# A CIN tower with an embedding lookup: a later first table load, an earlier layer 0, zero-padded dense rows and a split last copy

## The diff under test

Five things are changed. ScalarE's queue issues its table load (piece 0, 256 KB) only once GpSimd's three index rows are made. In `LATER` the multiplies, the layer 0 matmuls from the fifth on and the steps on `x1` are put earlier: the last layer 0 matmul of a chunk is put after bank (3, 4) instead of (3, 6), `x1_lo` after (3, 5) instead of (3, 7), its sum after (3, 7) instead of (3, 9). The 16 dense rows and the matching 16 rows of the first top weight are padded with zeros to 128 rows on the host, so that these matmuls contract over 128 rows. The four `warm` matmuls ahead of the last contraction are gone. The last copy of `g_ps` to `g_sb` is made in two halves, and the last layer's first 20 matmuls wait only for the first.

```diff
 LATER = Plan({(1, 5): (LEFT,)},
-             {(0, 0): (0,), (0, 5): (1,), (1, 0): (2,), (1, 5): (3,), (2, 0): (4,), (2, 5): (5,), (3, 0): (6,)},
-             {(0, 6): (0,), (1, 0): (1,), (1, 6): (2,), (2, 0): (3,), (2, 6): (4,), (3, 0): (5,), (3, 6): (6,)},
-             (3, 6), (3, 7), (3, 9))
+             {(0, 0): (0,), (0, 5): (1,), (0, 9): (2,), (1, 4): (3,), (1, 9): (4,), (2, 4): (5,), (2, 8): (6,)},
+             {(0, 6): (0,), (1, 0): (1,), (1, 6): (2,), (2, 0): (3,), (2, 5): (4,), (2, 9): (5,), (3, 4): (6,)},
+             (3, 4), (3, 5), (3, 7))
...
-WARM = (4, 2)
+WARM = 4
...
-        wt1d_sb = sb("wt1d_sb", [D, M1])
-        dense_sb = sb("dense_sb", [D, BT])
+        wt1d_sb = sb("wt1d_sb", [128, M1])
+        dense_sb = sb("dense_sb", [128, BT])
...
         @block.scalar
         def _(act):
 
+            act.wait_ge(index_made, 3)
             load_tables(act, 0)
...
             keep_g(NT - 2)
-            keep_g(NT - 1)
+            act.wait_ge(g_made, NT)
+            g_last = g_ps[:, 0:FS * SB].rearrange("k (j b) -> k j b", b=SB)
+            for j0, j1 in ((0, FS // 2), (FS // 2, FS)):
+                nc.scalar.activation(g_sb[:, j0:j1, SB * (NT - 1):], g_last[:, j0:j1, :], ACT.Copy).then_inc(g_kept, 1)
...
             wait_read(ends[TURN])
-            warm(WARM[1], z3_ps)
             last(*which)
             contract(NT - 1)
             h1_first(1)
             pe.wait_ge(g_kept, NT)
             for j in range(F):
+                if j == FS // 2:
+                    pe.wait_ge(g_kept, NT + 1)
                 end = mm(z3_ps[:, 0:BT], w2_sb[:, j, :], g_sb[:, j, :], start=j == 0, stop=j == F - 1)
...
-        "wt1d": Wt1[3 * H:],
+        "wt1d": np.concatenate([Wt1[3 * H:], np.zeros((128 - D, M1), Wt1.dtype)], axis=0),
...
-        own = {"ids": ids[mine], "dense": dense[mine].T}
+        own = {"ids": ids[mine], "dense": np.concatenate([dense[mine].T, np.zeros((128 - D, BT), dense.dtype)], axis=0)}
```

More of the change, by code:

```diff
@@ L799, in _ @@
             pe.wait_ge(warm_made, 1)
-            warm(WARM[0])
+            warm(WARM)
             pe.wait_ge(blocks_made, 2)
```

## The computation

```python
def _cin_layer(X0, Xi, W, b):                      # X0: B x 39 x 16
    Wr = W.reshape(H, F0, Fi)                      # H = 128
    return jnp.einsum('hjk,bjd,bkd->bhd', Wr, X0, Xi) + b[None, :, None]

e = jnp.stack([tbl_f[ids[:, f]] for f in range(39)], axis=1)
X0 = Xi = e
for W, b in ((W0, b0), (W1, b1), (W2, b2)):
    Xi = _cin_layer(X0, Xi, W, b)
    res.append(Xi.sum(axis=2))
z = jnp.concatenate(res, axis=1)                   # B x 384
h = jnp.concatenate([z, dense_ctx], axis=1)        # dense_ctx: B x 16
h = jnp.maximum(h @ W_top1 + b_top1, 0.0)          # 400 -> 512
h = jnp.maximum(h @ W_top2 + b_top2, 0.0)          # 512 -> 256
y = h @ W_top3                                     # 256 -> 1
```

## Where the time went without the edit

| what | before |
|---|---|
| time, median of 3 runs | 203.19 us (203.06 to 203.66) |
| the profiled execution's own time | 203.9 us |
| its span on the slowest core (core 7) | 202.1 us |
| spans of the 8 cores | 199.7 to 202.1 us |
| busy share of PE, DVE, POOL, ACT | 95%, 71%, 68%, 55% |
| share of the chain that ended last: PE, DVE | 85%, 7% |
| longest wait of PE in the program | 3.2 us, until 19.8 us (for VectorE's copies) |
| PE's granted clock from 16 to 20, 20 to 25, 25 to 32 us | 1.00, 0.66, 1.00 |
| PE's granted clock from 32 us to the end | 1.00 |

### One profiled run, no edit

One profiled execution on the slowest core, in us unless ns is written; L12 is line 12 of the kernel. 1 busy time (PEld: TensorE's weight loads), 2 busy tenths in 40 slices (PEclk: granted clock), 3 DMA queues, 4 the chain that ended last, 5 costly groups with the idle time before them and its releaser, 6 DMA issues.

```text
span 202.1 us, 3116 instructions; the slowest of 8 cores (199.7 to 202.1 us)
## 1 busy us (share of the span) xinstructions
PE 191.4 (95%) x913; PEld 150.6 (75%) x913; DVE 143.7 (71%) x438; ACT 111.2 (55%) x359; POOL 138.3 (68%) x145
## 2 busy tenths in 40 slices
PE   4883999999999999999999999999999999999995
PEld 3872999665677777767777776777777787887994
DVE  1608975847788789878676867999999889784001
ACT  3520564552667767678576667627465585783011
POOL 1757762134777898989999999987867888982000
PEclk9999699999999999999999999999999999999999
DMA  5899600522335555330002211000000000000000
GB/s 132 215 230 287 196 2 2 188 84 74 100 101 168 191 178 162 106 96 0 2 15 73 71 51 35 11 3 0 0 0 0 3 5 0 0 0 0 3 0 0
DMA packets 6691, 14.07 MB, mean 70 GB/s; under 512 B 1918, under 2 KB 3122, under 8 KB 6674
## 3 DMA queue, kind: packets, MB, share of 16 engines
q1 hardware_dynamic: 6050, 13.49, 22.2%
q0 software_dynamic: 480, 0.12, 0.6%
q10 hardware_dynamic: 144, 0.26, 0.5%
HBM read 9.25 MB, written 0.00 MB: 46 GB/s over the span
## 4 chain that ended last, share of the span: by engine, by line
PE 85%; DVE 7%; another core or an unknown queue 3%; DMA 2%; ACT 1%; issue 1%; DVEq 0%
PE y_ps L919 18%; PE y_ps L911 17%; PE y_ps L916 17%; PE x_ps L885 11%; PE g_ps L797 5%; PE y_ps L1025 4%; PE g_ps L928 4%; DMA ids_sb<-in_ids 2%; DVE emb L654 2%; DVE scaled L643 1%; DVE acc L769 1%; PE g_ps L866 1%; DVE x_lo L722 1%; PE y_ps L858 1%
## 5 line engine op out<-in xcount | busy, mean ns | idle before, releaser
L569 ACT ACTIVATE scaled<-y_ps,x_t 128x128 f32<-128x128 f32 x292 | 83.5, 369 | 51.6 <-PE y_ps L919 47.8
L769 DVE SCALAR_TENSOR_TENSOR acc<-y_ps,x_t,acc 128x128 f32<-128x128 f32 x300 | 84.3, 343 | 15.8 <-PE y_ps L919 15.0
L467 POOL TENSOR_TENSOR scaled<-scaled 128x512 f32<-128x512 f32 x57 | 76.3, 1339 | 24.3 <-ACT scaled L569 19.8
L911 PE MATMUL y_ps<-w_hi,x_hi 128*128 128x512 f32 (+1 forms) x160 | 72.9, 455 | 0.4 <-ACT x_hi L559 0.4
L919 PE MATMUL y_ps<-w_hi,x_lo 128*128 128x512 f32 (+1 forms) x160 | 62.6, 392 | 0.4 <-DVE x_lo L722 0.4
L916 PE MATMUL y_ps<-w_lo,x_hi 128*128 128x512 f32 (+1 forms) x160 | 62.4, 390 | 0.0
L911 PEld LDWEIGHTS y_ps<-w_hi,x_hi 128*128 128x128 f32 x160 | 30.1, 188 | 12.4 <-issue 3.7
L916 PEld LDWEIGHTS y_ps<-w_lo,x_hi 128*128 128x128 f32 x160 | 30.2, 188 | 10.6 <-issue 4.1
L919 PEld LDWEIGHTS y_ps<-w_hi,x_lo 128*128 128x128 f32 x160 | 30.1, 188 | 8.2 <-DVE x_lo L722 1.7
L885 PE MATMUL x_ps<-products,w_sb 117*128 117x512 f32 (+2 forms) x70 | 29.3, 510 | 0.0
L428 POOL DMA_INDIRECT emb<-in_tbl,ids_sb x15 | 15.0, 997 | 9.7 <-DMA ids_sb<-in_ids 3.7
(11 more groups left out here) (109 smaller groups left out, 163.7 us busy)
## 6 DMA issues: line engine op xcount, KB each, us to landing
products<-l_left SPq DMA_DIRECT2D x42, 78.0 KB
w_sb<-in_w SPq DMA_DIRECT2D x3, 832.0 KB, 5.1
g_sb<-in_w SPq DMA_DIRECT2D x2, 768.0 KB
products<-l_left SPq DMA_DIRECT2D x21, 58.5 KB
wt_sb<-in_wt SPq DMA_DIRECT2D x1, 768.0 KB, 4.5
w_sb<-in_tables SPq DMA_DIRECT2D x1, 640.0 KB
w_sb<-in_tables SPq DMA_DIRECT2D x1, 512.0 KB
g_sb<-in_w SPq DMA_DIRECT2D x1, 512.0 KB
```

What stands on the lines that cost most here:

```text
L467: nc.gpsimd.tensor_tensor(total, total, scaled[:, k, n, :], ALU.add).then_inc(pool_step, 1)
L569: end = nc.scalar.activation(scaled[:, g % 2, i, m * H:(m + 1) * H], y_ps[:, (NBANK * g + n) % YRING, m * H:(m + 1) * H], ACT.Copy, scale= ...
L769: nc.vector.scalar_tensor_tensor(into, y, x, into, ALU.mult, ALU.add).then_inc(stepped, 1)
L911: mm(out, hi, w1_hi[:, cols], start=True, stop=False)
```

## Timing with the edit

The edit saved 0.77% of the run time.

| what | before | after |
|---|---|---|
| median time | 203.23 us (20 runs) | 201.83 us (20 runs) |
| ratio | | 0.9923, 95% interval 0.9906 to 0.9940 |
| the profiled execution's own time | 203.9 us | 201.27 us |
| its span on the slowest core | 202.1 us (core 7) | 199.5 us (core 6) |

By the ratio the change is worth 1.56 us of 203.2 (1.2 to 1.9 us over the interval). The ratio leaves out three runs of the changed kernel in a slower state (203.8 to 203.9 us), which its median takes in. Single runs of the changed kernel scatter more than those of the kernel before, so one profile may show more or less than the medians do.

What follows compares the result with a forecast made beforehand. TensorE was taken to bound the kernel, busy 95% of the span. The terms 0.2 + 0.7 + 0.85 = 1.75 us gave 201.4 us, 200.6 to 202.5 in 8 of 10 cases; faster 0.88, same 0.08, slower 0.04.

Steps and rivals of the forecast that it cites:

- earlier ids: Program start: ids may land up to 0.5 us sooner, partly lost again in lookups and gathers; counted 0.2 us.
- two waits for `x1_lo` at chunk starts: Third and fourth chunk starts: 0.35 us lost at the third, likewise the fourth; ready in time two banks sooner, 0.7 us.
- the tail: Program end: last contraction waits for the sum alone, 0.7 us sooner; shorter first term and half copy 0.15; 0.85 us.
- The way to the other side: Before the last contraction: TensorE, idle some 0.7 us, gets half its clock; last layer up to 4 us longer, 204.5 us; little chance.

## Afterwards

### Why the prediction was right, and where its terms were off

The prediction was 201.4 us from 203.2, as the sum of three terms: 0.2 us for earlier ids, 0.7 us for two waits for `x1_lo` at chunk starts, and 0.85 us for the tail. Measured were 201.83 us, ratio 0.9923 (0.9906 to 0.9940), 1.56 us. The time came from two places, and the runs with one part alone show them: the new order of layer 0 with nothing else gave 0.9964 (0.9944 to 0.9985) of the time before, and the zero-padded dense rows with nothing else 0.9967 (0.9953 to 0.9981). The change without its new start of the program gave 0.9928 (0.9905 to 0.9952), as much as the whole change. So the main cause is these two: TensorE no longer waits for `x1_lo` (the low part of layer 1's input) at the start of the third and the fourth chunk, and it reaches the last contraction in time because 128-row matmuls don't take turns with 16-row ones. On every core layer 1 became 0.85 us shorter by the one, and the stretch from the last sum to the last layer 0.56 us shorter in the whole change and 0.58 by the padding alone.

**The waits for `x1_lo`: right, a little too small.** The trace before showed 0.35 us lost at the third chunk's start, where the matmul that reads `x1_lo` started 0.58 us after its forerunner instead of 0.23, and the prediction took 2 x 0.35 = 0.7 us for two chunk starts. The fourth chunk's start before shows the same loss (start us, us, engine, line, operation [idle before]):

```profile
125.22 0.40 PE L916 MATMUL y_ps<-w_lo,x_hi 128*128 128x512 f32 x1
125.81 0.50 PE L919 MATMUL y_ps<-w_hi,x_lo 128*128 128x512 f32 x1 [0.19 <-DVE x_lo L722]
```

The stretch from layer 1's first matmul to the last `x2` went from 147.7 to 146.85 us on every core, 0.85 us, and with the new order alone it did the same. The contractions of the two profiles show where: they run 1.20 us ahead of the kernel before in the second chunk (70.36 against 71.56 us), 1.63 in the third (96.80 against 98.43) and 2.07 in the fourth (132.25 against 134.32). So each wait cost 0.43 to 0.44 us, 0.08 more than the gap between the matmuls' starts; behind the gap the matmul itself had a record of 0.50 us instead of 0.40. Nothing was given back later: no new wait of TensorE appears between 50 us and the last group.

**The tail: right in its mechanism, mis-sized.** The prediction said that TensorE came late to the last contraction, held up by dense-row matmuls and by filler (matmuls whose result nobody reads), and would then be held by the sum `x2` alone. That is so: the contraction started 1.01 us after the start of the sum before (184.03 us), and 0.55 us after it now, and a padded pair took 0.22 us where the prediction had 0.23. The contraction and the last layer's first matmuls before, in the timeline:

```profile
185.04 0.70 PE L928 MATMUL g_ps<-diag,x 128*128 128x320 f32 x2
...
186.31 0.94 PE L1025 MATMUL y_ps<-g_sb,w_sb 128*128 128x128 f32 x6
```

But the step counted 0.7 us there, and it is 0.46 us; behind the contraction it counted 0.15, and it is 0.10 (1.27 us from the contraction to the last layer before, 1.17 now). The tail gave 0.56 us, not 0.85. The prediction took the start of the contraction from the chain of waits, where matmuls that overlap are laid end to end (185.20 us), and not from the timeline (185.04), and it took TensorE to start 0.18 us after the sum's end; it started 0.26 us after it (182.55 against 182.29).

The prediction took the padding and the leaving out of the filler together for this one step; the runs show that either one does most of it. With the padding alone, filler kept, the contraction started 0.39 us after the start of the sum and the time from there to the last layer fell from 2.28 to 1.70 us. With the filler left out and 16 dense rows, in the otherwise changed kernel, it was 1.89 (one run). With both it was 1.72, and with the padding and the split copy but the filler put back 1.57. So the padding by itself gives the tail's gain, the split copy (the last copy of `g_ps` in two halves) adds 0.13 us to it, and leaving out the filler, once the rows are padded, costs 0.15 us. Kept, the filler falls into a wait of TensorE that is there anyhow, and TensorE starts the contraction 0.39 us after the start of the sum behind the filler, 0.55 us behind 0.98 us of idling. Why it starts later there, these runs don't show: with 16 dense rows and no filler it also started 0.55 us after the start of the sum, with hardly any idling.

**The ids: the step was wrong in size and only in part right in its reason.** The prediction expected them up to 0.5 us sooner. Issued beside a queue that has not started yet, they came to VectorE 1.45 us sooner (2.73 against 4.18 us in the mean of the cores). With the load held back alone the time was 0.9979 of that before (0.9954 to 1.0004), 0.4 us by the ratio, and none at the interval's upper end. That a net 0.2 us is not contradicted is luck: nearly three times the expected gain came, and most of it was lost. With that load held back alone, the transposes of the embeddings, which follow the lookups, start 0.35 us sooner in the mean of the cores.

The prediction expected the loss in the lookups and gathers, and part of it is there. In the changed kernel the last gather is issued 1.1 us sooner (21.9 instead of 23.0 us in the mean of the cores), but on six of the eight cores ScalarE's last rounding ahead of the transposes waits for the gathers, 0.2 to 1.7 us. On core 4 (start us, us, engine, line, operation [idle before]):

```profile
26.27 0.24 ACT L523 ACTIVATE emb_x<-emb 128x48 fp32r<-128x48 f32 x1 [1.73 <-DMA emb<-in_tbl,ids_sb]
```

The prediction left out a second place, layer 1's weights. They are issued behind the tables, and the tables are all there 0.5 us later (the next load is issued at 10.54 instead of 10.04 us in the mean of the cores). The waits of ScalarE for them on the slowest core of the changed kernel up to 31 us (engine, line, waited for, us, times, longest):

```profile
ACT w_hi L519 <- DMA g_sb<-in_w: 3.3, 3, 1.9
```

On the slowest core before, ScalarE did not wait for these weights at all, and its chain led through the lookups; four other cores waited 1.4 to 2.1 us for them. How much of the 1.45 us was lost in which of the two places, the runs don't show. On the slowest core of the kernel with only the load held back, TensorE idled through such waits, its granted clock was then 0.83 and 0.60, and the transposes started 1.9 us after their input was ready, where another core of that run needed 0.1. The runs with the load held back also scatter more: 201.8 to 204.0 us and one of 205.5 with it alone, 201.5 to 202.4 with all the rest but not it.

**The way to the other side did not come in the changed kernel.** The prediction named a fall of the clock before the last layer, because TensorE idles there without its filler, with 204.5 us. In the changed kernel TensorE idled 0.98 us there, and the granted clock of the last layer was 1.00 on all eight cores of the profile. In the kernel with 16 dense rows and no filler one of eight cores had 0.62 from 182.5 to 187 us and took 1.6 us longer for the last layer, though its TensorE had hardly idled (it was busy 2.48 of the 2.50 us before). So such a fall came, without the wait that the prediction gave as its reason, and cost less than half of the up to 4 us that it was put at. One core in one run doesn't settle whether the missing filler had to do with it: it was in no core of the profiles that kept the filler, nor of the two that left it out and padded the rows.

### What to carry to other kernels

Look at the starts of the weight loads where matmuls over few rows stand among matmuls over 128: if the load starts with its matmul instead of ahead of it, zero rows on the host may be the cheaper form, as here. When two parts of a change free the same engine ahead of the same wait, ask what each gives alone, for here either one brought TensorE there in time, and both together were no better than the padding alone. And an input that lands sooner pays only up to the next load that the work behind it needs: here 1.45 us of earlier ids ended at gathers that were still under way, and on the slowest core at weights that came half a us later.

### What the runs showed of the hardware

- A pair of records over 16 rows and the pair over 128 rows behind it followed each other by 0.42 us, all over 128 rows by 0.22 us, with the weight load starting 0 and 0.11 us ahead of its matmul. The Trainium skill, page "TensorE: Matmul & The Clock Gate", section "Why this matters for your kernels", says that a single matmul over 32 rows takes as long as one over 128. No run here has a 16-row matmul by itself. In alternation the two forms had records of the same length (0.48 and 0.49 us for a pair, against 0.39 where all had 128 rows), but both were slower than 128 rows throughout, so for this pattern the measurement decides.
- A load of 19.5 KB landed 1.45 us sooner (at VectorE 2.73 instead of 4.18 us) because a load of 256 KB from another queue was issued at 1.31 instead of 0.74 us; the kernel in which nothing else was changed had the ids at 2.40 to 2.97 us. The Trainium skill, page "DMA: Bandwidth & Descriptors", section "Queues, rings and completion order", says that each DMA engine takes turns between the queues that have work, a whole packet at a time. The trace agrees in so far as the small load lost time to the other queue, and no run here shows single packets.
